# New orders on five engines and the DMA queue in an eight-core graph attention kernel, other banks, and fillers in the banks of the scores

## The diff under test

The lists of PE, ACT, DVE, POOL and the DMA queue hold the same stages of the same units in another order, and the banks of the TensorE stages are given out anew. Only the fillers differ in number: 30 instead of 35 at the start, 30 instead of 26 near the end. A seventh name for a bank, 6, stands for the first bank of the scores; a filler there first waits until the last transposed scores have been read out. The code of all other stages is the same.

```diff
 PE_STEPS = """
-warm@0:0 warm@1:0 warm@2:0 warm@3:0 warm@4:0 warm@5:0 warm@6:0 warm@7:0 warm@8:0 warm@9:0 warm@10:0 warm@11:0
-warm@12:0 warm@13:0 warm@14:0 warm@15:0 warm@16:0 warm@17:0 warm@18:0 warm@19:0 warm@20:0 warm@21:0 warm@22:0
-warm@23:0 warm@24:0 warm@25:0 warm@26:0 warm@27:0 warm@28:0 warm@29:0 warm@30:0 warm@31:0 warm@32:0 warm@33:0
-warm@34:0 q_T_01@1:0 qk_T_2@1:1 k_T_01@1:2 v_proj@0:3 q_T_01@3:4 scores@0 v_proj@1:5 qk_T_2@3:0 k_T_01@3:1 probs_T0@0
-probs_T1@0 v_proj@2:2 scores@1 context@0:3 q_T_01@5:4 out_proj@0:5 v_proj@3:0 qk_T_2@5:1 probs_T0@1 y_T@0:2 probs_T1@1
...
-h_proj@31:5 gat_probs_T0@29:3 gate_proj@31:0 logits2@30:3 gat_probs_T2@29:5 logits1@30:1 logits0@30:4
-gat_probs_T1@29:2 warm@42:5 warm@43:5 src_dst@31:5 weighted_T@29:0 warm@44:2 warm@45:2 warm@46:2 warm@47:2 warm@48:2
-warm@49:2 gat_probs_T0@30:2 o_back@29:5 logits2@31:4 logits1@31:0 logits0@31:2 gat_probs_T1@30:1 gat_probs_T0@31:1
-gat_probs_T2@30:5 warm@50:2 warm@51:2 warm@52:2 weighted_T@30:2 warm@53:3 gat_probs_T1@31:3 warm@54:1 o_back@30:1
-warm@55:5 warm@56:5 gat_probs_T2@31:5 warm@57:0 warm@58:0 weighted_T@31:0 warm@59:2 warm@60:2 o_back@31:2
+warm@0:1 warm@1:1 warm@2:1 warm@3:1 warm@4:1 warm@5:1 warm@6:1 warm@7:1 warm@8:1 warm@9:1 warm@10:1 warm@11:1
+warm@12:1 warm@13:1 warm@14:1 warm@15:1 warm@16:1 warm@17:1 warm@18:1 warm@19:1 warm@20:1 warm@21:1 warm@22:1
+warm@23:1 warm@24:1 warm@25:1 warm@26:1 warm@27:1 warm@28:1 warm@29:1 q_T_01@1:1 k_T_01@1:0 qk_T_2@1:5 v_proj@0:2
+scores@0 v_proj@1:3 k_T_01@3:4 q_T_01@3:2 v_proj@2:5 probs_T1@0 probs_T0@0 qk_T_2@3:3 context@0:1 scores@1 v_proj@3:0
+out_proj@0:2 qk_T_2@5:3 q_T_01@5:1 probs_T1@1 y_T@0:3 probs_T0@1 k_T_01@5:5 context@1:2 scores@2 h_proj@0:4
...
+logits1@27:2 probs_T1@30 probs_T0@30 out_proj@29:1 gat_probs_T2@27:0 weighted_T@26:5 scores@31 src_dst@28:3
+context@30:5 o_back@26:0 gate_proj@28:3 logits1@28:5 gat_probs_T1@27:2 gat_probs_T0@27:4 out_proj@30:3 y_T@29:0
+logits0@28:2 weighted_T@27:4 probs_T0@31 probs_T1@31 o_back@27:0 logits2@28:4 h_proj@29:1 context@31:5 gate_proj@29:0
+y_T@30:1 gat_probs_T1@28:3 out_proj@31:5 h_proj@30:0 gat_probs_T0@28:1 src_dst@29:4 gate_proj@30:3 gat_probs_T2@28:4
+y_T@31:1 logits0@29:5 weighted_T@28:3 logits2@29:4 logits1@29:1 o_back@28:2 src_dst@30:3 h_proj@31:0 gat_probs_T0@29:5
+warm@30:3 warm@31:3 warm@32:3 warm@33:3 warm@34:3 logits0@30:3 logits1@30:4 gat_probs_T2@29:0 warm@35:6
+gat_probs_T1@29:1 logits2@30:5 warm@36:2 warm@37:2 src_dst@31:1 gate_proj@31:0 weighted_T@29:4 logits1@31:0
+gat_probs_T1@30:2 logits0@31:1 gat_probs_T2@30:4 logits2@31:2 o_back@29:5 warm@38:6 warm@39:6 warm@40:6 warm@41:6
+warm@42:6 warm@43:6 gat_probs_T0@30:3 warm@44:6 warm@45:6 warm@46:6 warm@47:6 warm@48:6 warm@49:6 warm@50:6
+weighted_T@30:5 warm@51:3 warm@52:3 o_back@30:3 gat_probs_T1@31:5 gat_probs_T0@31:0 warm@53:4 warm@54:4
+gat_probs_T2@31:4 warm@55:5 warm@56:5 warm@57:5 weighted_T@31:5 warm@58:2 warm@59:2 o_back@31:2
...
 ACT_STEPS = """
-first_weight@0 first_weight@1 first_weight@2 x_T_high@0 x_T_high@1 x_T_high@2 x_T_high@3 weight_high@0 weight_high@1
-weight_high@2 q_out_01@1 qk_out_2@1 weight_high@3 k_out_01@1 weight_high@4 x_T_high@4 weight_high@5 q_out_01@3
-att_exp0@0 x_T_high@5 att_exp1@0 weight_high@6 qk_out_2@3 k_out_01@3 probs_T_out0@0 probs_T_out1@0 weight_high@7
...
+first_weight@0 first_weight@1 first_weight@2 weight_high@0 x_T_high@0 x_T_high@1 weight_high@1 weight_high@2
+k_out_01@1 x_T_high@2 x_T_high@3 q_out_01@1 qk_out_2@1 weight_high@3 att_exp0@0 att_exp1@0 k_out_01@3 q_out_01@3
+x_T_high@4 probs_T_out0@0 probs_T_out1@0 weight_high@4 qk_out_2@3 context_high@0 weight_high@5 x_T_high@5 att_exp1@1
...
 DVE_STEPS = """
-blank_tile@0 x_T_low@0 x_T_low@1 x_T_low@2 x_T_low@3 weight_low@0 weight_low@1 weight_low@2 selectors@0 scale_bq@0
-masks@0 masks@1 weight_low@3 v_bias@0 constants@0 x_T_low@4 weight_low@4 att_max0@0 att_max1@0 weight_low@5 x_T_low@5
-v_bias@1 att_reciprocal@0 weight_low@6 v_bias@2 weight_low@7 x_T_low@6 context_low@0 att_max0@1 att_max1@1 att_sum@0
-att_reciprocal@1 att_stats@0 att_mean_var@0 v_bias@3 x_T_low@7 att_norm@0 y_T_low@0 h_bias@0 att_max0@2 att_max1@2
...
+blank_tile@0 weight_low@0 x_T_low@0 x_T_low@1 weight_low@1 scale_bq@0 weight_low@2 x_T_low@2 x_T_low@3 masks@0
+att_max0@0 att_max1@0 weight_low@3 v_bias@0 att_reciprocal@0 v_bias@1 selectors@0 v_bias@2 x_T_low@4 weight_low@4
+context_low@0 att_max1@1 x_T_low@5 constants@0 att_max0@1 att_sum@0 att_stats@0 att_reciprocal@1 att_mean_var@0
+v_bias@3 att_norm@0 masks@1 weight_low@5 x_T_low@6 y_T_low@0 weight_low@6 weight_low@7 x_T_low@7 context_low@1
...
 SP_STEPS = """
-load_x_T@0 load_x_T@1 load_x_T@2 load_x_T@3 bias_columns@0 head_selectors@0 load_x_T@4 load_adj@0 load_x@0 load_x@1
-load_x_T@5 load_x@2 constants@0 load_x@3 bias_rows@0 bias_rows@1 bias_rows@2 weight@3 weight@4 weight@5 weight@6
-load_x_T@6 weight@7 load_x_T@7 weight@8 weight@9 load_x_T@8 weight@10 load_x@4 load_x_T@9 dst_rows@0 load_x@5
-load_x_T@10 load_x@6 load_x_T@11 dst_rows@1 load_x@7 dst_rows@2 load_x_T@12 store@0 load_x@8 dst_rows@3 load_x_T@13
-load_x@9 dst_rows@4 store@1 store@2 load_x_T@14 load_x@10 dst_rows@5 load_x_T@15 load_x@11 store@3 dst_rows@6 store@4
-load_x@12 dst_rows@7 load_x@13 dst_rows@8 store@5 load_x@14 dst_rows@9 store@6 load_x@15 store@7 dst_rows@10 weight@11
...
+load_x_T@0 load_x_T@1 load_adj@0 load_x_T@2 bias_rows@0 constants@0 bias_columns@0 load_x_T@3 head_selectors@0
+weight@3 bias_rows@1 load_x@0 weight@4 load_x_T@4 weight@5 load_x_T@5 load_x_T@6 load_x@1 weight@6 load_x@2 weight@7
+load_x@3 load_x@4 load_x_T@7 dst_rows@0 load_x_T@8 load_x_T@9 load_x@5 dst_rows@1 load_x_T@10 dst_rows@2 load_x_T@11
+load_x@6 dst_rows@3 load_x@7 load_x_T@12 load_x@8 dst_rows@4 load_x@9 weight@8 load_x_T@13 bias_rows@2 store@0
+load_x@10 weight@9 dst_rows@5 store@1 dst_rows@6 load_x_T@14 load_x@11 load_x_T@15 weight@10 dst_rows@7 store@2
+load_x@12 store@3 load_x@13 dst_rows@8 store@4 load_x@14 dst_rows@9 dst_rows@10 store@5 load_x@15 store@6 weight@11
...
         S = ctx.enter_context(nc.psum_tensor("S", [128, 1024], f32))
-        W = [ctx.enter_context(nc.psum_tensor(f"W{i}", [128, 512], f32)) for i in range(BANKS)]
+        W = [ctx.enter_context(nc.psum_tensor(f"W{i}", [128, 512], f32)) for i in range(BANKS)] + [S]
 
 
         slots = [(sb(f"w{i}h", [128, KT, D], f32r), sb(f"w{i}l", [128, KT, D], f32r)) for i in range(WSLOTS)]
@@ -595,6 +594,9 @@
                 pe.wait_ge(d_blank, 1)
                 if ("warm", i) in freed:
                     pe.wait_ge(*freed["warm", i])
+                if bank["warm", i] is W[BANKS]:
+                    for b in range(2):
+                        pe.wait_ge(a_ptT[b], UNITS)
                 for _ in range(WARM):
                     mm(bank["warm", i][:, 0:128], blank[:, :], blank[:, :], start=True, stop=True)
 
```

More of the change, by code:

```diff
@@ L31 @@
[L31 to L84, removed]
-out_proj@25:5 probs_T0@26 logits0@23:3 gat_probs_T2@23:0 probs_T1@26 gate_proj@24:2 scores@27 weighted_T@22:1
@@ new lines @@
+context@2:1 scores@3 logits0@0:2 h_proj@1:3 out_proj@2:1 v_proj@5:4 gate_proj@1:3 probs_T1@3 probs_T0@3
+gat_probs_T2@0:5 qk_T_2@7:4 gat_probs_T1@0:1 scores@4 y_T@2:3 gat_probs_T0@0:4 src_dst@1:0 context@3:2 weighted_T@0:5
+h_proj@2:4 o_back@0:2 logits1@1:0 logits0@1:5 logits2@1:1 gate_proj@2:3 probs_T0@4 probs_T1@4 out_proj@3:4 scores@5
+context@4:0 src_dst@2:2 gat_probs_T1@1:3 k_T_01@7:5 logits0@2:3 y_T@3:4 v_proj@6:2 h_proj@3:4 logits2@2:2 logits1@2:1
+probs_T0@5 gat_probs_T2@1:0 probs_T1@5 out_proj@4:5 q_T_01@9:0 gat_probs_T0@1:4 gate_proj@3:2 gat_probs_T2@2:0
@@ new lines @@
+src_dst@3:1 context@5:4 weighted_T@1:2 scores@6 y_T@4:5 gat_probs_T0@2:1 v_proj@7:2 o_back@1:4 logits1@3:3 logits2@3:0
+logits0@3:5 gat_probs_T1@2:1 h_proj@4:2 probs_T1@6 probs_T0@6 out_proj@5:1 qk_T_2@9:2 context@6:4 weighted_T@2:0
+scores@7 gat_probs_T2@3:3 k_T_01@9:0 gate_proj@4:2 y_T@5:1 src_dst@4:3 o_back@2:4 gat_probs_T0@3:5 v_proj@8:3
+gat_probs_T1@3:5 probs_T1@7 logits0@4:1 logits1@4:0 logits2@4:2 probs_T0@7 h_proj@5:3 out_proj@6:4 q_T_01@11:5
+scores@8 weighted_T@3:3 context@7:0 gat_probs_T1@4:2 gat_probs_T2@4:4 gate_proj@5:5 o_back@3:0 src_dst@5:1 y_T@6:2
@@ new lines @@
+v_proj@9:4 h_proj@6:1 logits2@5:3 logits0@5:5 gat_probs_T0@4:4 out_proj@7:0 gate_proj@6:2 qk_T_2@11:4 weighted_T@4:1
+logits1@5:5 probs_T1@8 probs_T0@8 y_T@7:3 src_dst@6:4 o_back@4:1 gat_probs_T0@5:0 k_T_01@11:2 gat_probs_T2@5:4
+logits0@6:3 context@8:0 scores@9 logits2@6:4 h_proj@7:1 v_proj@10:2 out_proj@8:0 q_T_01@13:1 gate_proj@7:5
+gat_probs_T1@5:2 src_dst@7:3 logits1@6:1 probs_T0@9 probs_T1@9 gat_probs_T2@6:3 y_T@8:4 weighted_T@5:0 context@9:2
+scores@10 logits2@7:3 logits0@7:0 o_back@5:4 h_proj@8:5 qk_T_2@13:1 gat_probs_T1@6:2 v_proj@11:5 gat_probs_T0@6:4
@@ new lines @@
+out_proj@9:2 probs_T1@10 logits1@7:5 probs_T0@10 gate_proj@8:4 src_dst@8:0 weighted_T@6:1 context@10:0 scores@11
+y_T@9:2 o_back@6:3 gat_probs_T2@7:4 gat_probs_T1@7:1 v_proj@12:5 h_proj@9:2 logits2@8:5 logits0@8:1 logits1@8:0
```

(38 more changed lines are left out.)

491 lines of the change are left out of this document (242 added, 249 removed).

## What the kernel has to compute

```python
def attention(x, Wq, bq, Wk, bk, Wv, bv, Wf, bf, graph_mask):      # L0, L2
    q, k, v = heads(x @ Wq + bq), heads(x @ Wk + bk), heads(x @ Wv + bv)
    scores = einsum('bhqd,bhkd->bhqk', q, k) / sqrt(64)
    probs = softmax(scores + where(graph_mask, 0.0, -9e15)[:, None], axis=-1)
    return merge(einsum('bhqk,bhkd->bhqd', probs, v)) @ Wf + bf

def gat(x, adj, W, b, w_src, w_dst, H_w, H_b):                      # L1, L3
    h = einsum('bnd,ade->bane', x, W)
    th = tanh(h)
    attn = einsum('bane,aeo->bano', th, w_src) + swapaxes(einsum('bane,aeo->bano', th, w_dst), 2, 3)
    attn = where(attn >= 0, attn, 0.2 * attn)
    attn = softmax(where(~adj[:, None], -999.0, attn), axis=-1)
    out = elu(merge(einsum('banm,bame->bane', attn, h) + b))
    gate = sigmoid(x @ H_w.T + H_b)
    return gate * out + (1.0 - gate) * x

x = layernorm(x + attention(x, L0...)); x = layernorm(x + gat(x, adj, L1...))
x = layernorm(x + attention(x, L2...)); x = layernorm(x + gat(x, adj, L3...))
```

## Where the time went without the edit

| | |
|---|---|
| time, median of 3 runs | 581.01 us (580.78 to 582.14) |
| profiled execution | 582.36 us, span of its slowest core 580.5 us |
| spans of the 8 cores | 574.6 to 580.5 us, granted clock 0.978 to 0.987 |
| PE busy (weight load PEld) | 540.2 us, 93% (487.7 us, 84%) |
| DVE, ACT, POOL busy | 476.9 us, 477.5 us, 307.1 us |
| each load of x or of x transposed | 192 KB |
| each load of a weight | 576 KB |

### Profiler output for the unedited kernel

How to read it: one execution, slowest core, us unless ns; L and a number is a source line. 1 busy time by engine, 2 the same in 40 slices (tenths; PEclk the granted TensorE clock), 3 DMA queues, 4 the chain that set the end, 5 groups by cost and what they waited for, 6 DMA issues and landing times.

```text
span 580.5 us, 15935 instructions; the slowest of 8 cores (574.6 to 580.5 us)
## 1 busy us (share of the span) xinstructions
PE 540.2 (93%) x5185; PEld 487.7 (84%) x5185; DVE 476.9 (82%) x1242; ACT 477.5 (82%) x1741; POOL 307.1 (53%) x486
## 2 busy tenths in 40 slices
...
GB/s 218 206 220 158 32 39 18 44 29 56 29 29 16 29 31 40 60 29 1 45 15 29 30 29 17 43 15 30 29 16 30 31 29 29 16 16 16 16 30 28
DMA packets 15553, 26.46 MB, mean 46 GB/s; under 512 B 3056, under 2 KB 13552, under 8 KB 15472
## 3 DMA queue, kind: packets, MB, share of 16 engines
...
## 4 chain that ended last, share of the span: by engine, by line
DVE 34%; PE 23%; issue 15%; POOL 13%; ACT 8%; DMA 5%; SPq 1%; DVEq 0%; POOLq 0%; ACTq 0%
DVE W L1068 4%; ACT L L891 4%; DVE S L988 3%; PE W L588 3%; POOL pT L1158 3%; PE W L590 3%; PE W L589 3%; DVE mG L1077 3%; DMA xT<-in_xT 2%; POOL tail L1203 2%; DMA ws<-in_L_gnn_Wf 2%; POOL tail L1208 2%; PE W L742 2%; DVE tail L1119 2%; PE W L756 2%
## 5 line engine op out<-in xcount | busy, mean ns | idle before, releaser
L891 ACT ACTIVATE L<-W,mG 128x128 f32<-128x128 f32 x384 | 139.6, 401 | 18.6 <-DVE mG L1077 18.0
L891 ACT ACTIVATION_READ_ACCUMULATOR L<-W,mG 128x1 f32 x384 | 92.5, 241 | 0.0
L1158 POOL TENSOR_TENSOR pT<-pT,rT 128x384 f32<-128x384 f32 x64 | 54.1, 865 | 49.0 <-DVE rT L995 49.0
L1068 DVE COPY_PREDICATED_SCALAR W<-nota,masked 128x512 f32 x96 | 70.7, 740 | 5.7 <-ACT W L880 5.7
L842 ACT ACTIVATE pT<-S,mT 128x128 f32<-128x128 f32 x192 | 68.7, 383 | 4.6 <-DVE mT L988 4.3
L1174 POOL TENSOR_TENSOR hw<-th,rows 128x768 f32<-128x768 f32 x32 | 58.8, 1837 | 19.1 <-ACT th L875 18.6
L1077 DVE TENSOR_REDUCE mG<-W 128x4 f32<-128x512 f32 x96 | 65.5, 683 | 1.0
L742 PE MATMUL W<-ident,L 128*128 128x128 f32 x384 | 59.1, 277 | 6.0 <-ACT L L891 4.4
L880 ACT ACTIVATE W<-W 128x512 f32<-128x512 f32 x96 | 59.4, 626 | 4.0 <-PE W L732 3.9
L899 ACT ACTIVATE ptG<-W 128x512 f32<-128x512 f32 x96 | 58.1, 628 | 2.4 <-PE W L742 2.3
L742 PEld LDWEIGHTS W<-ident,L 128*128 128x128 f32 x384 | 45.5, 142 | 14.8 <-issue 7.7
...
## 6 DMA issues: line engine op xcount, KB each, us to landing
...
```

The source lines that it names most:

```text
L891: done = av(L[:, v % NL, a, :], bank[f"logits{t}", v][:, i * 128:(i + 1) * 128], ACT.Exp, bias=mG[:, v % NG, a:a + 1], accum_out=lG[:, v % ...
L1068: vec.copy_predicated(four(bank[f"logits{t}", v][:, :]), nota[:, v % GRAPHS, :].unsqueeze(1).to_broadcast([128, GB, 128]), masked[:, :].un ...
L1158: g.tensor_tensor(p_, p_, bc(rT[:, 3 * b:3 * b + 3], 128), ALU.mult).then_inc(g_pn[b], 1)
```

## Timing with the edit

Change in run time: -5.8%.

The changed kernel takes 547.25 us (546.70 to 549.70, 4 runs) against 581.34 us (580.78 to 582.14, 4 runs) of the kernel before: a ratio of 0.9421, 95% interval 0.939 to 0.9452, so 34.1 us or 5.8% less. The forecast was 575.0 us. In some executions, of either kernel, the cores of one die or of both are granted a lower clock throughout (0.80 to 0.94 on average) and take longer; such executions are left out of all times, and such cores out of all figures by core.

What follows compares the result with a forecast made beforehand. It took TensorE to bound the steady stretch and loads to pace the start. From 581.0 us it took 5 (loads), 0.5 (earlier maximum) and 0.5 (fillers at the end), giving 575.0 us, range 567.0 to 583.0.

Steps and rivals of the forecast that it cites:

- TensorE bounds the middle, so an order can win only small gaps there: Steady stretch, 217 to 290 us: TensorE busy 70.45 of 73 us, so no change, within 5 us.
- The start: First weights, 14.5 to 58 us: loads pace it; 1,552 KB less ahead, some 7.5 us of transfer, counted as 5 less.
- an earlier maximum: Start, VectorE: the first maximum of the scores, of graph 0, moves ahead of two splits; 0.5 us less.
- The fillers: End, 560 to 580.5 us: fillers, some in the scores' banks, can close gaps where the clock falls; 0.5 us less.
- The strongest other side: All 32 units: less regular orders make engines or queue wait 0.4 us more each, so 587.8 us; slower had 0.21.

## Review

### Why the prediction was right in its direction and far too small

**The main cause.** The kernel got 34 us faster (581.3 to 547.25 us) because the order of the five lists and of the loads was fitted anew, so that TensorE stands less before stages whose inputs are still under way on another engine. By equal shares of TensorE's work, the start brings 13.5 us, the middle 14.2 us and the end 7.1 us. The work of each engine is the same, the fillers apart. Runs with part of the new order bear the three parts out: with the new start alone the kernel took 574.5 us, with the new order up to the last 92 TensorE stages (30 of them fillers) 557.6 us, and with all of it 547.25 us.

**"TensorE bounds the middle, so an order can win only small gaps there": this is the step that failed.** The forecast put the middle at no change, because TensorE was busy 70.45 of 73 us. It was 14.2 us faster. The same profile page had the sign of it: the chain that ended last went through VectorE for 34% of the span, GpSimd 13%, ScalarE 8%, "issue" 15%, and TensorE only 23%. A busy share counts products that overlap: those of the projections start 0.117 or 0.175 us apart in the middle and are each recorded as 0.28 or 0.34 us long, so a short stop of TensorE between two of them leaves it busy on paper. From 217 to 507 us its matmuls are busy 284.67 us before and 288.87 us after, 1.4 points more, while 3.6% more of them start; its weight loads, which overlap less, 257.75 and 267.86 us, 3.5 points more:

```profile
217.00:507.00 290.00, 284.67 (x2729) 257.75 (x2731) 257.41 (x680) 260.06 (x963) 171.28 (x269) 1.00 0.09 28
```

```profile
217.00:507.00 290.00, 288.87 (x2826) 267.86 (x2825) 261.46 (x710) 268.27 (x1005) 176.10 (x284) 1.00 0.08 26
```

The first is the kernel before (2729 products, core 2), the second the changed one (2826 in the same time, core 6). The Trainium skill, "Perfetto Trace Analysis", section "Identifying the Most-Contended Engine", says that the busy share of matmuls is a poor measure of how close TensorE is to its limit because they are pipelined, and names the busy share of weight loads, beside the share of peak arithmetic, instead; these two rows agree.

**Where the middle's 14.2 us lay.** Measured against the median interval between products, TensorE's products started late in many short stops. In the middle those of the stage that needs GpSimd's pieces (src_dst) were 7.3 us late in all before and 2.8 us in the changed kernel, the transposes that need GpSimd's division (probs_T) 4.2 and 0.7 us, the transposes that need ScalarE's copy of the weighted output (o_back) 3.7 and -0.1 us, the logits 3.9 and 1.5 us, the transposes of loaded x 2.1 and 0.2 us, and the projections 3.6 and 1.6 us. That is 18.1 us less; some 4 us of it come back before the scores and two other kinds of transposes. VectorE's long waits are not the heart of it: it stood 2.2 us before each of six statistics late in the old middle, yet 8.8 of the 14.2 us were won before half of the work was done, ahead of all but one of its waits there.

**A wait of another engine arrives in the time in large part.** In the changed kernel, putting five statistics of VectorE back directly behind the stage on whose result GpSimd must first do two stages added 16.3 us to VectorE's waits on them and 20.1 us to the time (567.3 us), of which a lower granted clock can be up to 6 us. In the old kernel, moving such statistics later added some 16 us of waits on balance and 8.7 us of time.

**The start: the right mechanism, less than half of its size.** The forecast held that the early loads of x and the second half's bias rows, 1,552 KB, stood in the way of the first weights, worth 7.5 us of transfer, and counted 5, with 0.5 for an earlier maximum; the start brought 13.5. It left out the first half's bias rows (784 KB), which moved behind the fourth weight too. With all of them and a fourth load of x, 2,528 KB, put back in front of the fourth weight, the changed kernel took 554.5 us, 7.3 us more. The lists of ScalarE and VectorE handed the late weight on to what stands behind it: TensorE waited 5.9 us for a bias of v that stood behind the weight's split. As more bytes were moved than the forecast counted, and the granted clock fell to 0.76 for 14.5 us as well, the run does not tell whether 5 us was the right part for the 1,552 KB. The Trainium skill, "DMA: Bandwidth & Descriptors", section "Issuing engines are not separate DMA queues", says that all loads run on the same 16 DMA engines whoever issues them. The trace of the kernel before agrees: while ScalarE's three weights were also on their way, SyncE's first three loads of 192 KB took 8.7 us to land (median), and such loads over the whole kernel 2.4 us.

**What the forecast left out of the start.** The old lists split four transposed tiles before the first weight, which made TensorE's first product wait for the last of them to land. The diff showed the new order, and the forecast did not price it. With the old order of these splits, and these four tiles first in the queue, the median core span was 549.4 us instead of 543.2, 6.2 us more. The maximum of the first scores, counted as 0.5 us, came 15 us earlier (23.06 us against 38.20), but no run moved it alone. The two edits' effects at the last product, 7.2 and 6.2 us, sum to the start's 13.5 almost exactly; whether they add was not tested. In both the granted clock fell again in one window of 14.5 us, to 0.76 and to 0.88. The clock is part of the start's gain: from 14.5 to 58 us it was granted at 0.76 to 0.88 before and at 1.00 in the changed kernel, 7 us of full clock, which the forecast saw in its rows and gave no term.

**The fillers: about the size that was forecast.** The forecast counted 0.5 us less for them. Without the 14 in the banks of the scores the kernel took 547.6 us instead of 547.25, and its median core spans were about 1 us longer. What the forecast put at nothing is the end's order: with the old order of the last 92 TensorE stages the kernel took 557.6 us, 10.4 us more than the changed one: some 3 us of them were lost where the two orders meet and 6.4 us behind that.

**The strongest other side did not happen, and its mechanism is real.** It held that less regular lists could make an engine wait more in each unit. They waited less: between 60 and 505 us VectorE's waits sum to 51.5 us before and 40.0 us now, ScalarE's to 47.6 and 31.1 us (medians of the cores). But shifting one small TensorE stage of 20 units in the old kernel by at most two microseconds of work gave 634.0 us, 52 us more. VectorE's waits on just that stage rose from 2.3 to 46.1 us, and the late starts of TensorE's logits, which need its result through VectorE and a transfer, from 3.9 to 26.7 us. The granted clock, 0.953 to 0.961 in that run, can be up to 16 us of it.

**What stays open.** No run took one of the middle's stops away alone; the two attempts to take one kind of wait out of the old middle by one list made it slower, 634.0 and 590 us. Which of the five new lists did most was not tested, as no run exchanged the list of one engine alone. The banks of TensorE's stages changed together with their order in every run with a new order, so how much of the gain is the banks' is not shown either.
